# Row maxima by whole-array products and diagonal masking on GpSimd, in the causal layer of a five-layer tower

## The edit

The keys are kept in bfloat16 as `K_four`: for each tile of 128 keys a block of 512 columns, in which head h's keys stand on head h's 32 partitions and the rest is zero. One product of all 128 partitions then gives the scores of one tile of queries against one tile of keys for all four heads, and one reduction takes four maxima per query. These go to `part`, by query tile and key tile (tiles that the mask hides are filled with a large number ahead), and one reduction per image joins them. Key tiles beyond the diagonal are left out; the one on it gets a mask product of 512 columns. The keys' copy moves from VectorE in `rotary_heads` to GpSimd (and ScalarE for part of the first image), two images deep. The float32 scores are no longer masked by products: GpSimd sets the hidden exponentials to zero.

```diff
-    rows_of = [(t, e) for t in range(T) for e in range(t // (T // 2) + 1)]
+    rows_of = [(t, k) for t in range(T) for k in range(t + 1)]
+    PER = len(rows_of) // NU
...
+            def spread(b, heads):
+                if b >= 2:
+                    need(pool, r_made, use["rows", (b - 1) * len(rows_of) - 1] + 1)
+                for h in heads:
+                    need(pool, k_spread, NH * b + h - (2 if b else 0))
+                    nc.gpsimd.tensor_copy(K_four[grp(h), b % 2, :, h],
+                                          K_all[grp(h), b * S:(b + 1) * S].rearrange("p (t k) -> p t k", k=P)).then_inc(k_spread, 1)
+            def clear(n):
+                t, e = units[n % NU]
+                s0 = first_query(t, e)
+                for k in range(2):
+                    need(pool, exp_done, 2 * n + k + 1)
+                    x = ex[:, n % 2, 2 * k:2 * k + 2, s0:s0 + P]
+                    nc.gpsimd.affine_select(out=x, in_=x, compare_op=ALU.is_ge, fill=0.0, base=0,
+                                            pattern=[[0, 2], [1, P]], channel_multiplier=-1).then_inc(cleared, 1)
...
-            def rows(n, h):
-                b, k = divmod(n, NU)
-                t, e = rows_of[k]
-                w = keys_seen(t, e)
-                out = bank("rows", n, h)
-                mm = nc.tensor.matmul(out[:, 0:w], Q_bf[grp(h), b * S + t * P:b * S + (t + 1) * P],
-                                      K_bf[grp(h), b * S + e * HS:b * S + e * HS + w], start=True, stop=not diagonal(t, e))
-                if diagonal(t, e):
-                    mm = nc.tensor.matmul(out[:, w - P:w], ident_bf[:], masks[0], start=False, stop=True)
+            def rows(r):
+                b, k = divmod(r, len(rows_of))
+                t, s = rows_of[k]
+                if k == 0:
+                    need(pe, k_begun, 2)
+                    need(pe, k_spread, NH * (b + 1) - 2)
+                out = bank("rows", r)
+                mm = nc.tensor.matmul(out[:], Q_bf[:, b * S + t * P:b * S + (t + 1) * P],
+                                      K_four[:, b % 2, s].rearrange("p h k -> p (h k)"), start=True, stop=s < t)
+                if s == t:
+                    mm = nc.tensor.matmul(out[:], ident_bf[:], masks[0], start=False, stop=True)
                 mm.then_inc(r_made, 1)
...
-                if diagonal(t, e):
-                    for h in range(NH):
-                        mm = nc.tensor.matmul(p_s[:, h, s0:s0 + P], ident_bf[:], masks[1], start=False, stop=True)
-                        if h % 2 == 1:
-                            mm.then_inc(s_made, 1)
...
-                need(pe, exp_done, 2 * n + 2)
+                if diagonal(t, e):
+                    need(pe, cleared, 2 * diagonals(n + 1))
+                else:
+                    need(pe, exp_done, 2 * n + 2)
...
-                ahead = n + AHEAD < B * NU
-                for h in range(2):
-                    if ahead:
-                        rows(n + AHEAD, h)
+                if n + AHEAD < B * NU:
+                    for k in range(PER):
+                        rows((n + AHEAD) * PER + k)
                 total(n)
-                for h in range(2, NH):
-                    if ahead:
-                        rows(n + AHEAD, h)
...
-                reduce(dst, src[:, 0:keys_seen(t, e)], AX.X, ALU.max, negate=True).then_inc(r_taken, 1)
+                reduce(part[:, b % 2, :, t, s], src[:].rearrange("p (h k) -> p h k", h=NH), AX.X, ALU.max,
+                       negate=True).then_inc(r_taken, 1)
...
-                late = down[b % 2][:, :, T // 2:T]
-                tt(late, late, later[:], ALU.min).then_inc(joined, 1)
+                reduce(down[b % 2][:], part[:, b % 2], AX.X, ALU.min).then_inc(joined, 1)
...
+                        nc.gpsimd.memset(K_four[:], 0.0).then_inc(w_ready, 1)
+                        pool.wait_ge(w_ready, 5)
```

More of the change, by code:

```diff
@@ L571, in _, with rotary_heads @@
             need(dve, h_done, 2 * N)
-def rotary_heads(nc, tag, xn, ident, ident_bf, wqkv, rope, V_all, Q_all, Q_bf, K_all, K_bf):
+def rotary_heads(nc, tag, xn, ident, ident_bf, wqkv, rope, V_all, Q_all, Q_bf, K_all):
     with ExitStack() as ctx:
@@ L659, in parts @@
             def parts(b):
-                wait(dve, k_kept, b + 1)
+                wait(dve, q_kept, b + 1)
                 at = bass.ds(b * S, S)
-                nc.vector.tensor_copy(K_bf[:, at], K_all[:, at]).then_inc(cast, 1)
-                wait(dve, q_kept, b + 1)
                 nc.vector.tensor_copy(Q_bf[:, at], Q_all[:, at]).then_inc(cast, 1)
@@ L673, in _ @@
             parts(B - 1)
-            wait(dve, cast, 2 * B)
+            wait(dve, cast, B)
         @block.scalar
@@ L748, in _, with grouped_attention @@
             turn_qk(B - 1)
-def grouped_attention(nc, tag, xs, ident, ident_bf, w_o, V_all, Q_all, Q_bf, K_all, K_bf, masks):
+def grouped_attention(nc, tag, xs, ident, ident_bf, w_o, V_all, Q_all, Q_bf, K_all, K_four, masks):
     NH, HD, G = 4, 16, 32
@@ L770, in diagonal, with diagonals @@
         return e == t // (T // 2)
-    def keys_seen(t, e):
-        return min((t + 1) * P - e * HS, HS)
+    def diagonals(n):
+        return n // NU * T + sum(diagonal(t, e) for t, e in units[:n % NU])
     with ExitStack() as ctx:
         m = Scope(nc, ctx, tag + "a")
+        part = m.sb("part", [P, 2, NH, T, T])
         down = [m.sb(f"down{u}", [P, NH, T]) for u in range(2)]
-        later = m.sb("later", [P, NH, T // 2])
         shift = [m.sb(f"shift{u}", [NH * T, P]) for u in range(2)]
@@ L798, in grouped_attention @@
          inverted,
+         filled,
+         k_spread,
+         k_begun,
+         cleared,
          ) = (m.sem(n) for n in ("s_made", "exp_done", "pv_done", "z_kept", "r_made", "r_taken", "joined", "n_placed",
-                                 "inverted"))
+                                 "inverted", "filled", "k_spread", "k_begun", "cleared"))
         block = m.block()
@@ L812, in number_step @@
             if n + AHEAD < B * NU:
-                for h in range(NH):
-                    number("rows", n + AHEAD, h)
+                for k in range(PER):
+                    number("rows", (n + AHEAD) * PER + k)
             if n >= 0:
@@ L827, in grouped_attention, with _ @@
             number(kind, B - 1, 1)
+        @block.gpsimd
+        def _(pool):
+            def spread(b, heads):
[13 more added lines that the diff above has]
+                                            pattern=[[0, 2], [1, P]], channel_multiplier=-1).then_inc(cleared, 1)
+            nc.gpsimd.memset(part[:], 3e38).then_inc(filled, 1)
+            need(pool, filled, 1)
+            spread(0, range(2))
+            spread(1, range(NH))
+            for n in range(B * NU):
+                b, u = divmod(n, NU)
+                if diagonal(*units[u]):
+                    if u == T:
+                        need(pool, k_spread, NH * min(b + 3, B) - 2)
+                    clear(n)
+                if u == 5 and b + 2 < B:
+                    need(pool, cleared, 2 * diagonals(n))
+                    spread(b + 2, range(NH))
         @block.sync
@@ L896, in score @@
                     mm = nc.tensor.matmul(p_s[:, h, s0:HS], K_all[grp(h), b * S + t * P:b * S + (t + 1) * P],
-                                          Q_all[grp(h), b * S + e * HS + s0:b * S + (e + 1) * HS],
-                                          start=True, stop=not diagonal(t, e))
-                    if h % 2 == 1 and not diagonal(t, e):
+                                          Q_all[grp(h), b * S + e * HS + s0:b * S + (e + 1) * HS], start=True, stop=True)
+                    if h % 2 == 1:
                         mm.then_inc(s_made, 1)
-                if diagonal(t, e):
-                    for h in range(NH):
-                        mm = nc.tensor.matmul(p_s[:, h, s0:s0 + P], ident_bf[:], masks[1], start=False, stop=True)
-                        if h % 2 == 1:
-                            mm.then_inc(s_made, 1)
             def total(n):
@@ L968, in keep_totals @@
                 nc.scalar.copy(z[:, e], p_z[:]).then_inc(z_kept, 1)
+            for h in range(2, NH):
+                nc.scalar.copy(K_four[grp(h), 0, :, h], K_all[grp(h), 0:S].rearrange("p (t k) -> p t k", k=P)).then_inc(k_begun, 1)
             raise_scores(0)
@@ L986, in bank, with maxima, join @@
                 return p_r[use[key] % NR]
[L988 to L992, removed]
-                    need(dve, r_made, use["shift", b - 2] + 1)
-                src = bank("rows", n, h)
-                dst = down[b % 2][:, h, t:t + 1] if e == 0 else later[:, h, t - T // 2:t - T // 2 + 1]
-                reduce(dst, src[:, 0:keys_seen(t, e)], AX.X, ALU.max, negate=True).then_inc(r_taken, 1)
-            def join(b):
-                need(dve, r_taken, use["rows", (b + 1) * NU - 1, NH - 1] + 1)
-                late = down[b % 2][:, :, T // 2:T]
-                tt(late, late, later[:], ALU.min).then_inc(joined, 1)
+            def maxima(r):
```

(31 more changed lines are left out.)

## The program it belongs to

```
q = q * cos + _rotate_half(q) * sin
k = k * cos + _rotate_half(k) * sin
k = jnp.repeat(k, NREP, axis=1)
v = jnp.repeat(v, NREP, axis=1)
scores = jnp.einsum('bhtd,bhsd->bhts', q, k) / jnp.sqrt(jnp.float32(HD))
causal = jnp.tril(jnp.ones((Tx, Tx), dtype=bool))
scores = jnp.where(causal[None, None], scores, jnp.float32(-1e+30))
att = jax.nn.softmax(scores, axis=-1)
y = jnp.einsum('bhts,bhsd->bhtd', att, v).transpose(0, 2, 1, 3).reshape(Bx, Tx, Cx)
x = x + y @ wo.T
```

## The kernel as it stood

| | |
|---|---|
| median of 3 runs | 3272.32 us (3268.19 to 3289.78) |
| profiled execution: its own time | 3281.63 us |
| profiled execution: span, mean granted clock | 3279.8 us, 0.864 |
| TensorE busy over the span | 2709.0 us (83%) |
| VectorE busy | 2239.3 us (68%) |
| ScalarE busy | 1378.5 us (42%) |
| GpSimd busy | 558.6 us (17%) |

### One profiled run, no edit

The page is one execution under the profiler, slowest core; times in us unless marked ns, Lnnn a source line. Parts: engine busy times, 40 slices in busy tenths (PEclk is TensorE's granted clock), DMA queues, the critical chain, the costliest instruction groups (busy, mean ns, idle before and its releaser), DMA issues. The chain is left out here.

```text
span 3279.8 us, 38770 instructions
## 1 busy us (share of the span) xinstructions
PE 2709.0 (83%) x14131; PEld 1038.1 (32%) x14166; DVE 2239.3 (68%) x3387; ACT 1378.5 (42%) x2209; POOL 558.6 (17%) x560
## 2 busy tenths in 40 slices
PE   3235999999999999999995667944699999569997
PEld 3222333333333333333332222314333333422222
DVE  6686888888898888887553455664645444357665
ACT  3112555555555555555544334533233333423332
POOL 1375333333333333300002000000000000000000
PEclk8556999999999999999997888976577677689998
DMA  3132111111111111100000000000000000000001
GB/s 104 42 105 77 44 52 44 47 47 45 49 43 52 42 50 45 47 14 1 1 1 1 4 1 1 1 1 3 0 1 1 1 1 1 1 15 1 1 1 26
DMA packets 50451, 83.33 MB, mean 25 GB/s; under 512 B 23216, under 2 KB 33456, under 8 KB 50272
## 3 DMA queue, kind: packets, MB, share of 16 engines
q0 software_dynamic: 24576, 67.14, 7.0%
q1 hardware_dynamic: 25696, 13.83, 1.5%
HBM read 78.11 MB, written 2.10 MB: 24 GB/s over the span
## 5 line engine op out<-in xcount | busy, mean ns | idle before, releaser
L1629 ACT ACTIVATE l0a_ex<-l0a_p_s 128x512 f32<-128x512 f32 x1024 | 555.8, 595 | 643.9 <-PE l0a_p_s L1493 640.6
L1790 DVE TENSOR_REDUCE l0a_down<-l0a_p_m 128x1 f32<-128x1024 f32 x512 | 625.4, 1222 | 231.6 <-PE l0a_p_m L1476 231.2
L1416 POOL DMA_INDIRECT tkd_patch<-pixels,tk_I_all x512 | 510.8, 998 | 766.4 <-DVE tkd_half L1700 624.7
L1493 PE MATMUL l0a_p_s<-l0a_q_full,l0a_K_two 64*128 64x512 f32 x2048 | 583.6, 647 | 16.1 <-ACT l0a_ex L1629 16.1
L1505 PE MATMUL l0a_p_z<-l0a_ex,l0a_V_two 128*64 128x512 f32 x2048 | 552.3, 617 | 17.4 <-DVE l0a_z L1802 17.0
L1493 PEld LDWEIGHTS l0a_p_s<-l0a_q_full,l0a_K_two 64*128 64x128 f32 x2048 | 155.4, 186 | 432.0 <-ACT l0a_ex L1629 314.4
L960 ACT ACTIVATE q1a_ex<-q1a_p_s 128x1024 f32<-128x1024 f32 (+1 forms) x192 | 145.1, 807 | 306.7 <-PE q1a_p_s L903 217.0
L996 DVE TENSOR_REDUCE q1a_down<-q1a_p_r 128x1 f32<-128x512 f32 (+3 forms) x256 | 143.2, 588 | 133.4 <-PE q1a_p_r L852 80.6
L1476 PE MATMUL l0a_p_m<-l0a_K_bf,l0a_q_bf 64*128 64x512 bf16 x1024 | 200.2, 384 | 22.4 <-DVE l0a_down L1790 22.4
L2154 PE MATMUL m1e_p_a<-m_X_all,m1e_w_in 64*128 64x512 f32 x352 | 199.2, 646 | 19.7 <-DVE m1e_spread L2237 16.4
L2227 ACT ACTIVATE m1e_act_h<-m1e_p_a 128x512 f32<-128x512 f32 x176 | 105.1, 597 | 238.0 <-PE m1e_p_b L2154 238.0
(11 more groups left out here) (427 smaller groups left out, 3648.7 us busy)
## 6 DMA issues: line engine op xcount, KB each, us to landing
tks_patch<-patches SPq DMA_DIRECT2D x8, 1024.0 KB, 5.4
tkd_patch<-pixels,tk_I_all POOLq DMA_INDIRECT x512
l0a_q_full<-l0a_shift SPq DMA_DIRECT2D x128, 4.0 KB
out_tokens<-g_hid SPq DMA_DIRECT2D x1, 2048.0 KB, 11.1
m1e_w_in<-w SPq DMA_DIRECT2D x2, 340.0 KB
q_Q_all<-q1a_shift SPq DMA_DIRECT2D x32, 4.0 KB
m1e_w<-w SPq DMA_DIRECT2D x1, 320.0 KB
l1a_q_full<-l1a_shift SPq DMA_DIRECT2D x16, 4.0 KB
```

What stands on the lines that cost most here:

```text
L1416: nc.gpsimd.indirect_dma_start(out=patch[r][:, n, :], out_offset=None, in_=d["pixels"], in_offset=bass.IndirectOffsetOnAxis(ap=I_all[:, ta ...
L1493: mm = nc.tensor.matmul(p_s[(2 * u + r) % 3][:], K_two[half_of(r), b % 2, t * P:(t + 1) * P], q_full[i % 3][half_of(r), r * HS:(r + 1) * H ...
L1629: nc.scalar.activation(ex[:, c % RE], p_s[c % 3][:], ACT.Exp).then_inc(exp_done, 1)
L1790: reduce(down[i % 2][:, t:t + 1], p_m[:], AX.X, ALU.max, negate=True).then_inc(m_taken, 1)
```

## On the chip

The kernel now needs 2.9% less time.

The changed kernel takes 3182.96 us (median, 3176.84 to 3185.16), the kernel before 3277.23 us in the same comparison (3268.19 to 3289.78). The ratio is 0.9708 with a 95% interval of 0.9678 to 0.9737: 94 us less, 2.9%.

The account below looks back on a forecast made before the run. TensorE was taken to set the time in the grouped attention, VectorE to bound the lead. From 3272 us, less 57 saved, plus 9 of preparation gave 3224; a slight clock lift made it 3216 us, range 3160 to 3262.

Parts of the forecast that it names:

- a term that the prediction had put at 8 us: Whole kernel: denser products may also lift TensorE's granted clock a little, taking the sum from 3224 to 3216 us.
- an unchanged mix of the two levels: Grouped attention: with the mix of lower and higher clock as before, 7 to 8 us saved per image.
- 28 less 20: TensorE per image at the lower clock: about 28 us of products go, an estimated 20 us come.
- 17 less 11: TensorE per image at the higher clock: about 17 us of products go, an estimated 11 us come.
- its 53: After the lead: rows made for 81 of the 96 units, at 7 to 8 us per image, save 53 us.
- The 401.56 of 421 us: Grouped attention: TensorE's products and weight loads cover 401.56 of 421 us, so TensorE sets the time.
- 0.27 us for a selection of 128 columns: GpSimd's masking of the scores: 0.27 us per selection, which should hide behind the next unit's scores.
- 9 us of longer preparation: Preparation, on the path everything waits for: memset of 8192 bf16 columns 6.9 us, wider masks about 2.
- The lead was forecast to stay near 34 us: Lead: VectorE's reductions, 36 of 686 ns against 48 shorter ones, bound it, so it stays near 34 us.
- The 4 us promised for the tail: Tail: about 4 us saved by score masks that leave TensorE.
- The way that the prediction named to no gain at all: Attention: gaps from VectorE and GpSimd hold the clock low; 3281 us; no own chance, within 1% 0.22.

## Looking back

### Why the prediction was right, and where its sum was off

**Direction and range were right.** A gain of 56 us to 3216 us was forecast, with a range of 3160 to 3262 us; the kernel went from 3277 to 2.9% less, 3183 us, a gain of 94 us. That it came out inside the range is in part luck: most of the gain came by a term that the prediction had put at 8 us.

**The main cause of the outcome is TensorE's granted clock.** In the stretch where row products and scores run together the clock rose from 0.72 to 0.97, and the stretch shrank from 388.3 to 266.4 us. Before, TensorE waited some 1.35 us at the start of each image for the DMA that places the softmax's shift; at every one of these waits the clock fell to the lower level and stayed there for most of the next 18 to 41 us, although TensorE was busy. In that one trace an image with some 18 us at the lower level took 50.95 us and the next, with 41 us of it, 60.61 us. After, the wait is 2.4 us, the clock falls at five of eight waits only, and in the midst of the stretch it is back within about 4 us.

**That whole-array row products bring the clock back sooner is shown by two runs.** With the old number, widths and masks of row products, but each over all 128 partitions against zero-padded keys, the stretch took 286.5 us at a clock of 0.96 and the kernel 3197.8 us, against 3278.5 (ratio 0.9805, interval 0.9744 to 0.9866). With the narrow products kept and one more whole-array product added ahead of each pair, the clock was 0.95 and the kernel took 3270.4 us, no longer than before in spite of 192 more products. What it is in these products stays open: they fill four times the rows, and with a mask on all 128 partitions they also follow one another more closely (below), and no run separates the two. **That the wait is what lowers the clock at an image's start is shown by a third:** with narrow products, but row maxima and shift two units earlier so that the wait is gone, the clock stayed at 1.00 for 164 us on end, the stretch took 315.5 us at 0.90 on average, and the kernel 3216.0 us against 3276.7. The Trainium skill, "TensorE: Matmul & The Clock Gate", section What's actually happening, says that "the default state is throttled, and activity releases the throttle". After the change the trace agrees (back at 1.00 after about 4 us); before it the measurement decides: TensorE was busy for 36.00 of 36 us by the profile, and the clock stayed at 0.50.

**The step that failed: the clock, which the prediction let lift "a little".** It assumed an unchanged mix of the two levels in its sum and gave 8 us for the lift; it saw the clock swing, but did not ask what TensorE had waited for where it fell. From one copy of an image's shift to the next, the period of an image was 56.6 us before ((2765.58 - 2425.76) / 6) and 39.0 us after ((2665.57 - 2431.74) / 6). With narrow products at clock 1.00 and no wait it was 43.9 us (2440.03 to 2483.93), so 45.3 us with the wait of 1.35 us. Of the 17.6 us per image that the change gained, the clock thus gave 11.3 and the work 6.3, net of a wait that grew by 1 us. The stretch makes rows for 81 units of 12 to an image, 6.75 images: about 76 us of clock and 43 of work, an estimate from these periods. The clock's term was thus put nearly 70 us too low. The traces differ by 113 us over the layer; what runs before it took 14.7 us more in the execution traced after the change, and the medians differ by 94.

**The work was near the forecast, with one part not foreseen.** The prediction put the saving at 8 us per image at the lower clock (28 less 20) and 6 at the higher (17 less 11); 6.3 was measured, nearly all at the higher. Its own 7 to 8 us times 6.75 images is 47 to 54 us, so its 53 stood near the top. The 401.56 of 421 us that it read as products and weight loads are the products alone, which leaves the reading that TensorE set the time as it was. Part of the saving is not fewer products, but that whole-array products follow their masks closely: 0.54 us for a pair with masks against 0.84 us for the narrow pair at the same clock. With this, and as many products as before, whole-array products in the old shapes had an image period of 41.6 us on average ((2674.51 - 2425.04) / 6).

**The masking on GpSimd was rightly judged a small part.** The prediction took 0.27 us for a selection of 128 columns, where the row it goes by has 292 ns; a selection here covers 256 columns, two heads, and took 0.41 us. It hid for the most part, as forecast: TensorE's products of exponentials and values waited for GpSimd 0.8 us in all, and their weight loads 4.6. Put into the kernel before by itself, the masking gained 17 us (3261.1 us, ratio 0.9950) at a clock of 0.70; taken out of the changed kernel, it cost 13 us (3196.1 against 3183.0 us).

**The preparation and the ends.** 9 us of longer preparation were predicted, 11.7 measured (147.2 to 158.9 us): beside the memset of the keys' array and the wider masks, the first row product now waits 7.1 us for copies on GpSimd. The lead was forecast to stay near 34 us, bound by VectorE; it is 29.2 us. Before, it was TensorE that filled it (33.45 of 34.5 us busy, at clock 0.50, VectorE 29.51); after, at 0.90, it is VectorE (27.64 of 29.2 us, TensorE 21.33). The 4 us promised for the tail did not come: it is 2.5 us longer, at a clock of 0.81 against 0.90.

**The way that the prediction named to no gain at all did not come about, and in a telling manner.** By it, gaps that VectorE and GpSimd put between products would hold the clock at its lower level, and the time would be 3281 us. Gaps did lower the clock, in both kernels, but the gap that counted was the wait for the shift's DMA, and with whole-array products the clock came back soon after it.

### What to carry to other kernels

Look at the granted clock in windows of a few microseconds, beside what TensorE waited for at each fall, before pricing a change of its products: a wait of 1.35 us per image cost some 11 us per image here, because the clock was slow to come back. The mean over a whole execution does not tell this: two executions of the kernel before with a mean clock of 0.900 and 0.904 took 3291.48 and 3280.16 us, where those with 0.865 took 3278 to 3282. Two cures worked, and either can be tried first: remove the wait (61 us gained by row maxima and shift two units earlier), or let the products fill the array, even with zeros (a ratio of 0.9805, some 44 to 84 us by its interval, with no product saved). Products on a quarter of the array's rows were not cheaper here than whole-array ones: with whole-array masks between them a pair took 0.84 us against 0.54 us, and without masks 0.45 against 0.44 us.

### What the runs showed of the hardware that was not expected

TensorE was busy for the whole of 36 us by the profile, and its clock stayed at 0.50, with products on 32 partitions (about half of its busy time there, 20.6 us by group) in turn with whole-array masks and sums. The same kinds of products held 1.00 for 164 us when no wait for the shift stood between them.

Adding 162 whole-array products to a stretch shortened it from 388.3 to 356.3 us. In the lead the same addition left the clock at 0.50 for all 45.7 us, with narrow products and whole-array ones still taking turns, while the lead of the changed kernel, with whole-array row products and masks only, had 0.90. Whether the rows filled or the turns make this difference was not tried.

One thing stays open. With the wait removed the clock still fell at 2600 and at 2692 us, for about 10 us each. Ahead of both falls TensorE had waited only 0.21 us, before the small products of the output projection (eight of 64 columns, 1.10 us in all). The same wait and products stand right ahead of the falls at 2569, 2685 and 2743 us in the kernel before, and of the one at 2621 us with the whole-array products added; in other images they pass without a fall. No run here tells what lowered the clock there.
